# Gelu's table loaded by its own instruction behind the norm's exponential, with new written-out orders on four engines

## The chip, the cores and the metric

The kernel runs on the eight cores of one Trainium2 chip. Every core computes two of the sixteen samples by itself: nothing is exchanged between cores, and all of them run the same program on other data. The metric is the device time of the slowest core in microseconds (us). The kernel before takes 173.59 us, the median of 3 runs (173.39 to 173.62).

## The reference, cut to what matters

A sample is 256 tokens by 128 features. A conditioning vector gives shifts, scales and gates, and then two blocks run one after the other on each sample:

- The causal block: layer norm, scale and shift; 16 heads with keys of 8 and values of 64 features; causal softmax over 256 tokens; an output product; the gated residual x1.
- The local block: layer norm, scale and shift; then two layers (l = 0, 1) of: token shift, q, k and v for 8 heads of 64 features, q and k divided by their norms and turned by a rotary table, softmax within a window of 64 tokens and the one before, output product and residual; token shift, layer norm, two products w1 (a and g, 384 padded hidden features each), a * gelu(g), product w2, residual. The result is gated and added to x1.

Both the norms and the softmax need the functions exp and ln. Gelu is in another table of the activation engine, so that each of the four MLPs of a core (two samples by two layers) changes the table twice: to Gelu's and back.

## The kernel before, in words

All of the data stays in SBUF with features on the 128 partitions; the weights arrive by DMA in the first 25 us. TensorE (PE) makes all products and transposes, ScalarE (ACT) the exponentials, squares, Gelu and part of the copies out of PSUM, VectorE (DVE) the masked maxima, rotary products, sums, norms and the other copies, and GpSimd (POOL) multiplies probabilities by the inverse sums and adds the two halves of the rotary.

There is no loop over stages. Every engine has small machines (Python generators), each of which issues its instructions and stops at a `yield`. A string in `ORDER` (line 86) says which machine goes on next, one letter for one step, and `follow` (line 105) carries it out. The order in which an engine gets its instructions is thus written out by hand for each engine, and an engine works strictly in that order: an instruction that waits for a semaphore holds all that stand behind it. The letters:

- `a` and `b`: the sample 0 and the sample 1, each through start, values, enter, qkv(0), mlp(0), qkv(1), mlp(1) (`sequence`, line 111).
- PE: `s` scores of four causal heads or of four local ones (L436, L452), `t` the transposes of one job's probabilities (L468), `v` the products with the values (L488, L508).
- ACT: `e` the exponentials of one job (two in a causal job, L680; four in a local one, L688), `k` a copy of turned probabilities (L699), `c` a copy of the context (L706).
- DVE: `m` the masked maxima of a job (L848, L863), `r` inverse sums, `k` copies of turned probabilities (L883), `c` context copies (L901), `x` and `y` rotary products of the sample 0 and 1, two steps a product (L990, L273).
- POOL: `n` probabilities times inverse sums (L374, L380), `l` the rotary tables times q's and k's scales (L361, L363; four steps, and they wait for the DMAs of `tables` and `qks`), `a` and `b` the rotary sums (L388) and the keys' scaling (L394).

A step is named here by its letter and its number from 0 on its engine: PE s7 is PE's eighth step of scores. Jobs 0 to 31 are causal heads (sample 0, then 1); jobs 32 to 35 are local ones of sample 0 in layer 0, 36 to 39 of sample 1 in layer 0, 40 to 43 of sample 0 in layer 1 and 44 to 47 of sample 1 in layer 1. So e40, m40, n-step 24 and t40 belong to the same job. An `a` or `b` step has different numbers on different engines. On PE, a19 to a22 are the first products of qkv(0, layer 0); b40 to b45 are those of qkv(1, layer 1) in the order q/k 0, 1, 2, v 0, q/k 3, v 1; b46 to b49 transpose the rotated q and k of that layer. a51 to a54 and b50 to b53 are the output products (L587) in the last layer, a55 and a56 (b54, b55) the norm's two products (L517, L525), a57 to a59 (b56 to b58) the three steps of w1 (L647), a60 to a62 (b59 to b61) those of w2 (L653).

The MLP on ACT is the generator `mlp` in the scalar block: the norm (`ln`: square L713, then Ln L717 and Exp L719), then in one step the waits for w1 and three Gelus (L787), then a written load of the table `natural_log_exp_and_others` (L789). The load of Gelu's table is not in the text; the compiler puts it ahead of the first Gelu, and in the trace it has the Gelu's line. Three of the four MLPs wait for the first two steps of w1 ahead of all Gelus (`need("w1_ps", s, NHC * l + 2)`); the last (sample 1, layer 1, where `spread` is true) has its blocks in other PSUM banks, and does not.

ORDER for ACT runs other steps between the norm and Gelu: in sample 0's layer 0, after the norm's exponential come the other sample's v 1, norm 1 and two copies of rotated q and k (L776), and only then the Gelu step. In sample 1's layer 0 it is the same with the samples exchanged. In layer 1 of sample 0 the Gelu step stands right behind the exponential.

Of the kernel before, what the change touches and what calls it, by code (L numbers as in the profile page):

```python
# [80 lines left out]
def evac_by_vector(i):  # L81
# [3 lines left out]

ORDER = {
    "pe": (
        "aaaasaasatatatsbtbtvtbbtstbtbtstvtbtbtsvtaataatvtaaaatsatatstatatavtatatvtabbatatvtsatbbbavsbbbtbtbv"
        "tbbtbavaaabbaabbbaasabbaaasatatatvtbbvabbabbaaabbsbaabbbsbbbtbbbbbtstbvbtstvaataavtabatbvabbababaabb"
        "bbabb"),  # L90
    "act": (
        "aaaaaaeeeaeekeaeebebkeebbbbecbkeeeeeckeebeceekeceaeakeaeaeacakaeaeeceakaaacaeaecebbebbbbbbaabbbbaabb"
        "eeaeaeaaaabbaaaabaabebbebebbbebbbbbebeeeaaababbb"),
    "dve": (
        "aaammmmarmmarmmkrakmkrmmbmkrkbmkmrmmkbkrmmrkmmrkmbmkkmrkmarkrmmkmmarkmkxxkaaxraxxxakmmkxrmkxaarakakm"
        "kmrmrbkmrkbrckyykyybbcbyyabbbbyyabmaaamarmmrkarxxakxraxkcakxxcbaaxxabambbbmbmryybyybrbyybrmyybbkbbkr"
        "mmkrckmrkcmrkarckkacabaaabbbbbab"),
    "pool": (
        "nnnlnnnnllnnnlnnnanaaananaaannnnbbbbbbbbnnnanaaaaaaanbnbbnbbbbbnnnnn"),
}  # L100


# [51 lines left out]
def build(nc, xT_in, wmod_in, qk_in, wv_in, wo_a_in, wqkv_in, qks_in, wo_l_in, w1_in, w2_in, cols_in,  # L154
          masks_in, lnmats_in, tables_in, out):
    with ExitStack() as ctx:
# [134 lines left out]
        def spread(s, l):  # L291
            return (s, l) == (NS - 1, DEPTH - 1)

        def mlp_place(s, l, g, c):

            steps, _ = mlp_places(s, l)
            return next((ap, NHC * l + k + 1) for k, step in enumerate(steps) for gk, ck, ap in step if (gk, ck) == (g, c))
# [5 lines left out]
        def pieces(s, n):  # L303

            return [slice(t * P, (t + 1) * P) for t in range(NT)] if (s, n) == (0, 0) else [slice(0, T)]

        def upto(s, n, k=0):

            return sum(len(pieces(s, m)) for m in range(n)) + k + 1

        def at(s, n, k=0):

            if (s, n) == (0, 0):
                return (D0[k][:, 0:P], D1[k][:, 0:P])
            return (D0[s if n else 0][:, 0:T], D1[s if n else 0][:, 0:T])
# [346 lines left out]
        def _(act):  # L662
# [8 lines left out]
            def need(name, s, k):  # L671
                act.wait_ge(S[name][s], k)
# [37 lines left out]
            def ln(s, n):  # L710
                for k, cols in enumerate(pieces(s, n)):
                    need("ln_xc", s, upto(s, n, k))
                    A(sq[s][:, cols], at(s, n, k)[0], ACT.Square).then_inc(S["ln_sq"][s], 1)  # L713
                yield
                for k, cols in enumerate(pieces(s, n)):
                    need("ln_var", s, upto(s, n, k))
                    A(rstd[s][:, cols], at(s, n, k)[1], ACT.Ln, bias=bias[:, 0:1]).then_inc(S["ln_log"][s], 1)  # L717
                    need("ln_log", s, upto(s, n, k))
                    A(rstd[s][:, cols], rstd[s][:, cols], ACT.Exp, scale=-0.5).then_inc(S["ln_rstd"][s], 1)  # L719
                yield  # L720
# [58 lines left out]

            def mlp(s, l):  # L780
                yield from ln(s, 2 + l)
                if not spread(s, l):
                    need("w1_ps", s, NHC * l + 2)
                for c in range(NHC):
                    src, ready = mlp_place(s, l, 1, c)
                    need("w1_ps", s, ready)
                    A(gg[s][:, c, :], src, ACT.Gelu, bias=cols[:, l, 3 + NHC + c:4 + NHC + c]).then_inc(S["gg"][s], 1)  # L787
                yield
                nc.scalar.preload_act_table_set("natural_log_exp_and_others")  # L789
                yield  # L790

            follow("act", e=exps(), k=keeps(), c=ctx_keeps(),
                   a=sequence(0, start, values, enter, qkv, mlp), b=sequence(1, start, values, enter, qkv, mlp))

        @block.vector
# [298 lines left out]
```

## Time and profile before

| | |
|---|---|
| time of the runs shown | 173.59 us (173.39 to 173.62) |
| profiled execution, slowest core (0), first to last instruction | 171.8 us |
| spans of the eight cores | 170.6 to 171.8 us |
| granted TensorE clock of every core | 1.000 |
| busy: PE, DVE, ACT, POOL | 154.2, 129.8, 118.8, 76.1 us |
| Gelu table loads, loads back to exp and ln | 4 and 4, each 1283 ns |
| share of the chain that ended last: PE, DVE, ACT | 63%, 21%, 10% |

The span leaves out what lies before the first and behind the last instruction; the profile's page gives for this execution no other time of its own. The runs' median stands 1.8 us above this span. The page's second part divides the span into 40 slices of 4.3 us, one digit each, in tenths of busy time. A row of a timeline begins with start and duration in us, then engine, line, operation and tiles, how many instructions are merged, and in square brackets how long the engine stood idle before it and whose end released it.

### The profile page before, as it was taken

The numbers are of one execution on the slowest core, as the hardware profiler recorded it, in microseconds if no ns is written. First come the engines' busy times: TensorE is split into PE (matmuls) and PEld (weight loads), VectorE is DVE, ScalarE is ACT, GpSimd is POOL, SyncE is SP. The second block draws the span as 40 slices with busy tenths as digits, with TensorE's granted clock in tenths as the row PEclk, the third lists the DMA queues.
The fourth block names the chain that finished last, engine by engine and source line by source line (L and its number), as shares of the span: only waits on it lengthen the run. The fifth ranks groups of instructions, "written<-read, shape, count | busy, mean of one in ns | idle before, by whom it ended". The sixth has DMA issues, their size and how long they took to land.

```text
span 171.8 us, 3865 instructions; the slowest of 8 cores (170.6 to 171.8 us)
## 1 busy us (share of the span) xinstructions
PE 154.2 (90%) x1279; PEld 103.6 (60%) x1279; DVE 129.8 (76%) x497; ACT 118.8 (69%) x390; POOL 76.1 (44%) x98
## 2 busy tenths in 40 slices
PE   7998999999988999989788999988996579999993
PEld 5884565667643567755455765746752267867682
DVE  0368789973899985498997699967589968977553
ACT  2469899998466984956147997237699847653853
POOL 0003856694654798233227327551415766340000
DMA  5999910000000002000002000001100020000001
GB/s 96 241 351 324 310 47 0 4 0 0 2 4 0 4 17 48 0 6 0 0 0 61 4 0 0 4 0 30 35 4 0 0 61 4 0 0 6 0 0 61
DMA packets 3251, 7.39 MB, mean 43 GB/s; under 512 B 544, under 2 KB 1696, under 8 KB 3104
## 3 DMA queue, kind: packets, MB, share of 16 engines
q1 hardware_dynamic: 2800, 6.63, 13.3%
q10 hardware_dynamic: 432, 0.53, 1.2%
q8 instruction: 10, 0.16, 0.4%
q14 instruction: 9, 0.07, 0.1%
HBM read 5.84 MB, written 0.26 MB: 36 GB/s over the span
## 4 chain that ended last, share of the span: by engine, by line
PE 63%; DVE 21%; ACT 10%; issue 3%; POOL 1%; DVEq 0%; ACTq 0%
PE ps_t L468 9%; PE ps_d L604 7%; PE ps_d L587 7%; PE ps_v L488 7%; PE ps_d L647 4%; PE ps_v L413 4%; PE ps_s L436 4%; DVE rot L990 3%; DVE rot L273 3%; PE ps_d L630 3%; DVE probT L883 3%; PE ps_d L570 3%; DVE ss L959 3%; PE ps_s L452 3%; PE ps_d L517 2%
## 5 line engine op out<-in xcount | busy, mean ns | idle before, releaser
L374 POOL TENSOR_TENSOR prob_causal<-prob_causal,inv_causal 128x256 f32<-128x256 f32 (+1 forms) x32 | 25.7, 829 | 27.8 <-DVE inv_causal L890 27.8
L883 DVE COPY probT<-ps_t 128x384 f32<-128x384 f32 (+1 forms) x40 | 24.2, 604 | 8.4 <-PE ps_t L468 8.1
L680 ACT ACTIVATE prob_causal<-prob_causal,nmx_causal 128x128 f32<-128x128 f32 x64 | 28.3, 450 | 1.9 <-DVE nmx_causal L848 1.9
L380 POOL TENSOR_TENSOR prob_local<-prob_local,inv_local 128x512 f32<-128x512 f32 x16 | 16.7, 1041 | 27.7 <-DVE inv_local L894 27.7
L604 PE MATMUL ps_d<-w_qkv,hs 128*128 128x512 f32 x48 | 25.0, 616 | 4.0 <-DVE rot L273 3.7
L688 ACT ACTIVATE prob_local<-prob_local,nmx_local 128x128 f32<-128x128 f32 x64 | 24.8, 392 | 2.6 <-DVE nmx_local L863 2.6
L863 DVE CUSTOM_DVE_ANT_0 prob_local<-ps_s,masks,rn 128x128 f32<-128x128 f32 x64 | 18.4, 347 | 8.9 <-PE ps_s L452 8.9
L388 POOL TENSOR_TENSOR rot<-rot 128x512 f32<-128x512 f32 x16 | 20.4, 1272 | 3.8 <-DVE rot L273 3.6
L468 PEld LDWEIGHTS ps_t<-tables,prob_causal 128*128 128x128 f32 x96 | 10.3, 140 | 12.2 <-DVE probT L883 6.0
L468 PE MATMUL ps_t<-tables,prob_causal 128*128 128x128 f32 x96 | 16.9, 285 | 0.7 <-POOL prob_causal L374 0.5
L394 POOL TENSOR_TENSOR rot<-rot,rn 128x256 f32<-128x256 f32 x16 | 9.8, 614 | 17.4 <-DVE rn L977 16.9
L755 ACT ACTIVATE squares<-ps_d 128x512 f32<-128x512 f32 x16 | 9.5, 596 | 9.7 <-PE ps_d L604 6.4
L604 PEld LDWEIGHTS ps_d<-w_qkv,hs 128*128 128x128 f32 x48 | 7.8, 189 | 9.6 <-DVE rot L273 6.5
L776 ACT ACTIVATE qkT<-ps_d 128x512 f32<-128x512 f32 x16 | 8.8, 589 | 5.4 <-PE ps_d L630 5.4
L680 ACT ACTIVATION_READ_ACCUMULATOR prob_causal<-prob_causal,nmx_causal 128x1 f32 x64 | 12.5, 196 | 0.0
L688 ACT ACTIVATION_READ_ACCUMULATOR prob_local<-prob_local,nmx_local 128x1 f32 x64 | 12.2, 191 | 0.0
L488 PE MATMUL ps_v<-probT,rot 128*64 128x256 f32 (+1 forms) x128 | 12.2, 332 | 0.0
L647 PE MATMUL ps_d<-hT,w 128*128 128x256 f32 x42 | 11.1, 393 | 0.7 <-ACT rot L787 0.7
L990 DVE TENSOR_TENSOR rot<-ps_d,table 128x512 f32<-128x512 f32 x16 | 10.9, 682 | 0.7 <-ACT squares L755 0.7
L848 DVE CUSTOM_DVE_ANT_0 prob_causal<-ps_s,masks 128x128 f32<-128x128 f32 (+1 forms) x32 | 9.8, 352 | 1.6 <-PE ps_d L436 1.4
L273 DVE TENSOR_TENSOR rot<-ps_d,table 128x512 f32<-128x512 f32 x16 | 10.9, 682 | 0.0
L468 PE MATMUL ps_t<-tables,prob_local 128*128 128x128 f32 x64 | 10.1, 280 | 0.6 <-DVE probT L883 0.6
(122 smaller groups left out, 329.3 us busy)
## 6 DMA issues: line engine op xcount, KB each, us to landing
w_qkv<-in_wqkv SPq DMA_DIRECT2D x1, 1536.0 KB, 12.9
vl<-vl SPq DMA_DIRECT2D x8, 128.0 KB, 2.3
w<-in_w SPq DMA_DIRECT2D x1, 768.0 KB, 14.9
w_v<-in_wv SPq DMA_DIRECT2D x1, 512.0 KB, 7.6
w_oa<-in_wo_a SPq DMA_DIRECT2D x1, 512.0 KB, 8.5
w_ol<-in_wo_l SPq DMA_DIRECT2D x1, 512.0 KB, 13.5
w<-in_w SPq DMA_DIRECT2D x1, 384.0 KB, 15.8
tables<-in_tables SPq DMA_DIRECT2D x1, 320.0 KB, 8.2
```

The source lines that it names most:

```text
L273: engine.tensor_tensor(halves(rot2[s][:, n, :]), halves(DB[QB[n]][s])[:, :, :, ::-1], table[:, l, n % NT, 1].rearrange("p a (o b d) -> p a ...
L374: last = nc.gpsimd.tensor_tensor(p, p, inv[0][:, two, t:t + 1].broadcast_to(p.shape), ALU.mult)
L380: nc.gpsimd.tensor_tensor(p, p, inv[1][:, i % NR[1], :].rearrange("p (w b) -> p w b", b=1).broadcast_to(p.shape), ALU.mult).then_inc(norme ...
L388: nc.gpsimd.tensor_tensor(rot1[s][:, n, :], rot1[s][:, n, :], rot2[s][:, n, :], ALU.add).then_inc(S["l_added"][s], 1)
L468: last = nc.tensor.transpose(ps_t[:, b * P:(b + 1) * P], prob[m][:, i % NR[m], b * P:(b + 1) * P], ident)
L488: last = mm(ps_v[j * DV:(j + 1) * DV, cols], V[s][:, t, v:v + DV], probT[0][:, (c * QUAD + h) % NPT[0], of], start=t == 0, stop=t == 1)
L604: return mm(bank[s], hs[s][:, t * P:(t + 1) * P], w_qkv[:, l, c * UW:(c + 1) * UW], start=True, stop=True)
L647: last = mm(place, w_1[:, l, g, c * P:(c + 1) * P], hT[s][:], start=True, stop=True)
L680: A(p[:, cols], p[:, cols], ACT.Exp, scale=-1.0, bias=nmx[0][:, slot, t:t + 1], accum_out=sums[0][:, slot, t:t + 1]).then_inc(exped, 1)
L688: A(p[:, cols], p[:, cols], ACT.Exp, scale=-1.0, bias=nmx[1][:, slot, b:b + 1], accum_out=sums[1][:, slot, b:b + 1]).then_inc(exped, 1)
L863: last = V_.tensor_tensor_reduce(out=prob[1][:, slot, b * P:(b + 1) * P], in0=ps_s[:, j, p * T + t * P:p * T + (t + 1) * P], in1=mask_loca ...
L883: V_.tensor_copy(probT[m][:, i % NPT[m], :], ps_t[:, 0:n]).then_inc(kept, 1)
```

## The change

The activation engine's MLP gets one more step: the load of Gelu's table, an instruction of its own behind the norm's `ln`, and a `yield` after it. Each of ACT's four MLPs is thus five steps instead of four, and all later `a` and `b` steps of ACT have numbers one to two higher. The four order strings are new. Where the order of ACT is cut at the Gelu load, it stands in both layer 0 MLPs behind the same steps as Gelu before (the other sample's v 1, norm 1 and two q/k copies), directly ahead of Gelu; in layer 1 of both samples directly behind the norm's exponential. The written load back to exp and ln stood in sample 1's layer 0 behind two more copies of sample 0 (`b24 a36 a37 b25 e40`); now it follows Gelu directly (`b24 b25 b26 a37 a38 e40 e41`). No operation is added or taken away otherwise, and no amount of work changes; POOL's first step is now `l0`, and stood behind three `n` steps.

```diff
--- before.py
+++ after.py
@@ -85,18 +85,18 @@
 
 ORDER = {
     "pe": (
-        "aaaasaasatatatsbtbtvtbbtstbtbtstvtbtbtsvtaataatvtaaaatsatatstatatavtatatvtabbatatvtsatbbbavsbbbtbtbv"
-        "tbbtbavaaabbaabbbaasabbaaasatatatvtbbvabbabbaaabbsbaabbbsbbbtbbbbbtstbvbtstvaataavtabatbvabbababaabb"
+        "aaaasaaasatatstbtbtvtbbtstbtbtvstbtbtvtaataatsvtaaatastatatstatvtaatvtbbatbatatvatabtstaabvsbbbtbtbv"
+        "tbtbavbaaabbababbaasbabaaastatatvtavbbbbaabbaaabbsbaabbbsbbbtbbbtbbtvsbbatsvtataavtabtavbabbababaabb"
         "bbabb"),
     "act": (
-        "aaaaaaeeeaeekeaeebebkeebbbbecbkeeeeeckeebeceekeceaeakeaeaeacakaeaeeceakaaacaeaecebbebbbbbbaabbbbaabb"
-        "eeaeaeaaaabbaaaabaabebbebebbbebbbbbebeeeaaababbb"),
+        "aaaaaaeeeaeeakeeebebkecbbbbeekeeebecbekceeeeckeeeaeakeeaeeecaekeaacaakaaaacaaeceebbebbbbbbaabbbbaaab"
+        "beeeaeaaaaabbaaaabbbaaeebbbebbbbbbbebbeeeeaaaababbbb"),
     "dve": (
-        "aaammmmarmmarmmkrakmkrmmbmkrkbmkmrmmkbkrmmrkmmrkmbmkkmrkmarkrmmkmmarkmkxxkaaxraxxxakmmkxrmkxaarakakm"
-        "kmrmrbkmrkbrckyykyybbcbyyabbbbyyabmaaamarmmrkarxxakxraxkcakxxcbaaxxabambbbmbmryybyybrbyybrmyybbkbbkr"
-        "mmkrckmrkcmrkarckkacabaaabbbbbab"),
+        "aaammmmaramrmmmkarkmrkmmbmkrkbkmmrmmkrbkmkrmmbkmrkkrmmmmkarmkmmkmrakmmkrxxakrmmarxaxkrxxkaakaxaxakkm"
+        "kmrmrbkmkrbrkcbykyybcyybyabbybybabmaaamarmrkmrxxkrakackaxxcaxxbaxaxabambbbmbrmryybyybyybkrbbyybbkbmk"
+        "crmmkrmrckmrkarckkacbaaababbbbab"),
     "pool": (
-        "nnnlnnnnllnnnlnnnanaaananaaannnnbbbbbbbbnnnanaaaaaaanbnbbnbbbbbnnnnn"),
+        "lnnnnlnlnnnnnnnlnnnanaaaaaaannnnbbbbbbbbnnnnaaaaaaaanbnnbbbbbbbnnnnn"),
 }
 
 
@@ -779,6 +779,8 @@
 
             def mlp(s, l):
                 yield from ln(s, 2 + l)
+                nc.scalar.preload_act_table_set("gelu_and_others")
+                yield
                 if not spread(s, l):
                     need("w1_ps", s, NHC * l + 2)
                 for c in range(NHC):
```

## Rows read from the trace of the kernel before

**Rows 1.** The profile's page, part 2: PE's busy tenths in 40 slices.
```profile
PE   7998999999988999989788999988996579999993
```

**Rows 2.** Busy time of each engine by stretch: from:to, length, engines, PE clock, DMA.
```profile
17.00:31.00 14.00, 13.85 (x113) 8.24 (x110) 12.16 (x57) 13.34 (x50) 9.04 (x13) 1.00 0.33 113
127.00:141.00 14.00, 9.52 (x48) 4.95 (x52) 12.68 (x42) 10.97 (x42) 8.47 (x9) 1.00 0.08 19
```

**Rows 3.** Timeline of PE and ACT, 16 to 54 us: the gaps and scores s5.
```profile
16.71 0.52 PE L468 MATMUL ps_t<-tables,prob_causal 128*128 128x128 f32 x3 [0.53 <-POOL prob_causal L374]
...
35.41 0.38 PE L436 MATMUL ps_s<-raw 32*128 32x128 f32 x2
...
48.56 0.38 PE L436 MATMUL ps_s<-raw 32*128 32x128 f32 x2 [0.56 <-DVE nmx_causal L848]
...
53.27 1.12 PE L604 MATMUL ps_d<-w_qkv,hs 128*128 128x512 f32 x2 [0.65 <-DVE rot L273]
...
46.33 0.38 ACT L713 ACTIVATE sq<-ps_d 128x256 f32<-128x256 f32 x1 [1.35 <-PE ps_d L517]
```

**Rows 4.** DMA issue of qks and its landing; POOL's first product and table product.
```profile
qks<-in_qks SPq DMA_DIRECT2D x1, 128.0 KB, 7.5
...
3.77 0.71 SPq L336 DMA_DIRECT2D qks<-in_qks  x1
...
14.95 1.61 POOL L374 TENSOR_TENSOR prob_causal<-prob_causal,inv_causal 128x256 f32<-128x256 f32 x2 [14.07 <-DVE inv_causal L890]
```

**Rows 5.** Timeline, the first two Gelu loads and what follows the second.
```profile
94.16 1.28 ACT L787 ACT_TABLE_LOAD   x1 [0.29 <-PE ps_d L647]
...
120.14 1.28 ACT L787 ACT_TABLE_LOAD   x1 [0.30 <-PE ps_d L647]
...
125.11 0.34 DVE L863 CUSTOM_DVE_ANT_0 prob_local<-ps_s,masks,rn 128x128 f32<-128x128 f32 x1
...
125.67 0.48 DVE L1030 SCALAR_TENSOR_TENSOR yT<-ps_d,cols,y1T 128x256 f32<-128x256 f32 x1 [0.21 <-PE ps_d L653]
```

**Rows 6.** Timeline, the last two Gelu loads and what stands beside them.
```profile
157.89 1.28 ACT L787 ACT_TABLE_LOAD   x1 [2.59 <-PE ps_d L647]
...
159.58 1.21 ACT L787 ACTIVATE rot<-ps_d,cols 128x256 f32<-128x256 f32 x3 [0.40 <-PE ps_d L647]
...
162.91 0.42 ACT L719 ACTIVATE rstd<-rstd 128x256 f32<-128x256 f32 x1
163.34 1.28 ACT L787 ACT_TABLE_LOAD   x1
```

**Rows 7.** Timeline of ACT: q/k copies, load back, first squares of sample 1's layer 1.
```profile
123.94 1.09 ACT L776 ACTIVATE qkT<-ps_d 128x512 f32<-128x512 f32 x2 [1.29 <-PE ps_d L630]
125.04 1.28 ACT L789 ACT_TABLE_LOAD   x1
...
128.01 0.60 ACT L755 ACTIVATE squares<-ps_d 128x512 f32<-128x512 f32 x1
```

**Rows 8.** Timelines of DVE, POOL, ACT and PE, 134 to 146 us.
```profile
134.36 0.32 DVE L863 CUSTOM_DVE_ANT_0 prob_local<-ps_s,masks,rn 128x128 f32<-128x128 f32 x1
...
139.79 0.17 DVE L972 TENSOR_TENSOR rsq<-rn 128x16 f32<-128x16 f32 x1 [0.62 <-ACT rn L768]
...
142.45 0.62 POOL L394 TENSOR_TENSOR rot<-rot,rn 128x256 f32<-128x256 f32 x1
...
144.98 0.58 ACT L776 ACTIVATE qkT<-ps_d 128x512 f32<-128x512 f32 x1
...
145.61 1.10 PE L452 MATMUL ps_s<-qkT 64*64 64x128 f32 x32
```

**Rows 9.** The chain that ended last, in order of time: start, length, what; 140 to 159 us.
```profile
140.78 1.10 PE ps_s L452 x32
...
155.63 1.12 PE ps_v L508 x24
...
158.72 0.43 DVE y1T L1001
```

## The prediction

> **What bounds the kernel now.** I read the slices first: there the reader is to see that TensorE (PE) is at 9 or more in most of them, down to 8 or 7 at 47 to 56 us and 82 to 86 us, and falls to 6 and 5 only in slices 30 and 31, 129 to 137 us [rows 1]. Then the stretches: from 17 to 31 us PE works 13.85 of 14.00 us with ACT at 13.34, and from 127 to 141 us only 9.52 of 14.00 us, with DVE at 12.68 and ACT at 10.97 [rows 2]. So there are two regimes. Up to about 74 us PE is the bound and new orders can gain only its gaps; after it two samples' chains take turns through PE, ACT and DVE, and an order matters by what it lets a chain wait for. Last the timelines around each Gelu load and around the gaps [rows 3, 5 to 9].
>
> **The loads alone.** Nothing is added in work: four Gelu loads of 1.28 us were there and are there. What counts is where each starts. In layer 0 of either sample the load stood idle 0.29 and 0.30 us for the first step of w1 [rows 5]. The new order puts it behind the same four steps of the other sample, so it can start when they end: 0.29 and 0.30 us earlier, no more; the words "behind the exponential" are true in the code, not in these two stretches. Even that is cut. Behind it, DVE works through one job's maxima, three products a * gelu and the next job's maxima without a hole, until 125.45 (the last of the maxima: 125.11 + 0.34), while yT starts at 125.67 after 0.21 us of idle [rows 5]. With PE 0.30 earlier DVE becomes the later one, and yT gains 0.21, not 0.30. The same pattern stands in the first MLP, so 0.2 there: together 0.4 us.
>
> In layer 1 of sample 0 the load waited 2.59 us for w1, ended at 159.17, and Gelu still waited 0.40 us for w1's second step [rows 6]. The new load runs right behind the exponential and is wholly hidden; Gelu still starts at 159.58 by PE: nothing. In the last MLP the load is already behind the exponential (162.91 + 0.42, then 163.34) [rows 6]: nothing.
>
> The rule that speaks against the change stands in the Trainium skill, "ScalarE: Activation LUTs", What ACT_TABLE_LOAD costs: a switch is a load of about 1.28 us and a drain of about 1.38. Here the load begins 0.01 us behind the exponential's end [rows 6], so by the trace there is no drain; what the rule would do is the third rival.
>
> **The load back.** In sample 1's layer 0 the load back stood behind two q/k copies, 125.04 to 126.32, and ahead of e40 [rows 7]. ACT had been idle 1.29 us before the copies, waiting for PE [rows 7]. Now the load stands in that hole (the load at 120.14 [rows 5] with 1.28, and 1.21 for three Gelus as in [rows 6], ends at 122.63; + 1.28 = 123.91, and the copies began at 123.94), so that ACT is 1.28 us ahead from e40 on. The new order spends it on e41 (four exponentials, 1.55 us), ahead of the first squares of qkv(1, layer 1). The squares at 128.01 [rows 7] waited for PE, whose product comes 0.5 us earlier (0.4 from above, and 0.1 for the steps exchanged between 98 and 115 us: DVE's k29, k30 and c2 of sample 1 now stand ahead of two sums of sample 0, so that sample 1's y1T comes sooner, but warming products and transposes t36 and t37 delay PE ahead of them; the two nearly cancel); ACT is through with e41 at 127.6. Both give squares at 127.5 to 127.6: 0.45 us gained, and e41 out of the way.
>
> **127 to 151 us, the main term.** DVE bounds this stretch. Before, m43 (four maxima, 134.36 to 135.5) filled DVE's wait for the squares of q/k 3, and sums 2 (0.6 us) and the copy k32 (0.6) stood behind the rotary products, ahead of bound, norm and refine, whose first step starts at 139.79 after 0.62 us for ACT [rows 8]. The new order puts k32 and sums 2 into the wait and m43 behind refine, where DVE was idle anyway. That takes 1.2 us out ahead of refine; with the 0.5 from above, POOL scales the last keys at 140.8 instead of 142.45 [rows 8]. The scores s15 (145.61) waited for one more thing, ACT's copy at 144.98, which stood behind the exponentials e44 [rows 8]; these now stand behind it. On the other side PE does v12 (1.1 us) ahead of s14: s14 then starts at 140.3, 0.5 earlier than before (140.78) [rows 9], not more. Then two transposed blocks, the project step a51 and t43, and s15 starts at about 143.3 to 143.5, 2.1 to 2.3 us earlier. DVE has m44, m45, k35, m46, c5, k36 and m47 in a row behind it: m47, and the exponentials e47 behind it, come 2.1 us earlier. I take 2.1 us for this stretch with all before it, 1.6 by itself; its bounds are 0.4 (PE s14 and DVE's m44 to m47 set all that follows, and only the 1.28 us of ACT and nothing else is carried on) and 2.4.
>
> **The tail.** The chain goes t47, v15 (155.63), y1T of sample 1 (158.72) [rows 9]. t47 stands behind a56 before and ahead of it now, which would give v15 0.7 us more; but a57 of sample 0 stands ahead of b52 and gives it back: its norm comes only 2.1 earlier. From a57 on the orders are the same but for DVE's b28 ahead of a32 (0.87 us, in a wait) and b29 ahead of a35. Nothing more, 0.
>
> **Up to 98 us.** PE's gaps before 60 us are 0.53, 0.56 and 0.65 us [rows 3]. The first is a wait for POOL's n0; now a second product of values stands ahead of it (its 0.9 us fills the gap, and delays s1 by 0.9). The second, s7 for m27: the same by my count (m27 ends at 48.5 again). The third, a product that waits for DVE's rotary: v4 (1.45 us) now stands ahead of it, so the gap goes. Half of 1.2 us I take as gained, the other half as used up by new small gaps: 0.4 to 0.6, taken 0.4. Bounds: +1.0 (slower) and -1.7, all gaps. POOL's `l0` ahead of `n0` waits for qks, which lands at 3.77 + 7.5 = 11.3 us; its 1.06 us end at 12.4 and n0 starts at 14.95 [rows 4]: hidden by 2.5 us, and 1 us of each that it comes later than that is on the path.
>
> **Sum.** 0.4 (loads) + 0.1 (98 to 115 us) + 1.6 (127 to 151 us) + 0.4 (before 98 us) = 2.5 us off a span of 171.8: 169.3. The runs' median stands 1.8 above that span (173.59 - 171.8), so 171.1 us.
>
> **Rivals.**
> 1. The second half gives less: 127 to 151 us is bound by PE's own order (t42 and v12 ahead of s14) and by DVE's row of maxima, and the early orders give nothing. For it: v12 was idle filler between q/k transposes before, and now is on the path. Against: s14 wasn't what s15 waited for. Gain 0.4 + 0.1 + 0.4 = 0.9: 172.7 us.
> 2. Slower. s5 (35.41) [rows 3] moves behind v2, t13, t14, t15 and four projection steps, 1.45 + 3 x 0.45 + 4 x 0.43 = 4.1 to 4.5 us later, and so do the exponentials e20 to e23 (4 x 0.88 = 3.5 us on ACT), with the sample 0's square (46.33) behind them [rows 3]. By my count they end at 45.7, 0.6 ahead of that square. If ACT, which is at 13.34 of 14 us in the stretch before [rows 2], comes to them later, each us above 0.6 delays sample 0's norm and PE with it. It decides when they end 3.1 us later than counted, that is with all four behind the square's time: 0.6 us slower than now, 174.2 us. Against it: m20 to m23 no longer wait for turned slots and run in one row.
> 3. A table switch costs a drain, in rows: if the load back now delays q/k copies that came right after it (123.94) by 1.4 us, s13 and m42 follow by that, ahead of yT's successors, and the gain is 2.5 - 1.3 = 1.2: 172.4 us. The Trainium skill's page above has that figure. Against it: the row without a gap [rows 6].
> 4. It does nothing: gains at 127 us are swallowed by the in-order wait at a57, whose norm comes no earlier: 173.5 us.
>
> **How the numbers follow.** Forecast 171.1 us with chance 0.60, rival 1 (172.7) 0.20, rival 3 0.03, rival 4 (173.5, no change) 0.07, rival 2 (174.2, slower) 0.10. The range reaches from 169.9 (all early gaps gone) to 173.2, which takes in rivals 1 and 3 and leaves out 4, 2 and some 3 in 100 below. A measurement of this kernel can tell about 0.2% (0.35 us) from no change. Faster: 0.60 + 0.20 + 0.03 = 0.83; the same 0.07; slower 0.10.
>
> **What would show it.** The two layer 0 loads start with no idle before them, directly behind a q/k copy, and yT follows DVE's maxima, not PE. Sample 0's layer 1 load stands behind its exponential, with Gelu still waiting for PE. The load back at 122 us, and two jobs' exponentials in a row ahead of the squares. PE's busy share in slices 30 and 31 above 6 and 5. s15 no more than 3.2 us behind s14 (4.8 before [rows 8, 9]). PE without the gap at 53 us, and sample 1's x1T (L950) no later than before. It is wrong if that x1T comes later, or if s15 still waits for a copy behind exponentials.

## The result and the profile after

The changed kernel takes 173.12 us against 173.47 for the kernel before, medians of eight runs each on one chip: ratio 0.9976, with a 95% interval of 0.9965 to 0.9986. It is faster by about 0.35 us, just above what can be told from no change. Forecast were 171.1 us and 2.5 us gained: the sign came true and one seventh of the size. One of the eight runs of the kernel after took 177.13 us, with a lower granted clock on its longest core (0.980), and is left out of the ratio. The profiled execution of the kernel after spans 171.3 us on its slowest core (2), that of before 171.8.

From the page of the kernel after: busy time by engine, PE's slices, and the chain that ended last.

```profile
PE 153.6 (90%) x1279; PEld 102.9 (60%) x1279; DVE 133.8 (78%) x497; ACT 119.4 (70%) x390; POOL 76.3 (45%) x98
...
PE   7999899999979989997996989988996697899993
...
PE 45%; DVE 37%; ACT 9%; issue 6%; POOL 1%; DVEq 0%
```

Three things are to be seen. DVE is busy 133.8 us with 497 instructions, where the same 497 took 129.8 before: 4.0 us more with no work added. It lies in steps that read and write SBUF: in summed durations by group, the refine's products L974 and L976 take 2.4 us more together and the steps that write hs and hT 2.0 (where steps overlap, the busy time counts them once). DVE's share of the chain is 37%, from 21%. And PE's slices 30 and 31 are 6 and 6 (6 and 5 before, [rows 1]), but the three behind them read 9, 7, 8 where before had 7, 9, 9.

The same in two stretches of the kernel after (columns as in [rows 2]):

```profile
127.00:141.00 14.00, 10.71 (x73) 6.13 (x74) 13.40 (x39) 7.98 (x25) 8.92 (x10) 1.00 0.08 19
141.00:151.00 10.00, 8.36 (x130) 6.50 (x131) 8.92 (x44) 8.62 (x41) 5.33 (x6) 1.00 0.01 2
```

and the last of them in the kernel before:

```profile
141.00:151.00 10.00, 9.40 (x144) 7.33 (x136) 8.50 (x43) 6.47 (x29) 5.59 (x7) 1.00 0.01 2
```

From 127 to 141 us PE works 1.19 us more than before (10.71 against 9.52 [rows 2]), and from 141 to 151 us 1.04 less. The work came earlier and the end of it did not: gained and given back inside one layer. DVE has 22.32 of these 24 us busy, 21.18 before.

The loads, in ACT's timeline of the kernel after (answers to [rows 5 to 7]):

```profile
93.07 1.28 ACT L782 ACT_TABLE_LOAD   x1
...
118.58 1.06 ACT L776 ACTIVATE qkT<-ps_d 128x512 f32<-128x512 f32 x2
119.66 1.28 ACT L782 ACT_TABLE_LOAD   x1
120.96 1.20 ACT L789 ACTIVATE rot<-ps_d,cols 128x256 f32<-128x256 f32 x3
122.18 1.28 ACT L791 ACT_TABLE_LOAD   x1
123.47 1.09 ACT L776 ACTIVATE qkT<-ps_d 128x512 f32<-128x512 f32 x2
...
127.60 0.60 ACT L755 ACTIVATE squares<-ps_d 128x512 f32<-128x512 f32 x1
...
155.03 1.28 ACT L782 ACT_TABLE_LOAD   x1
158.94 1.20 ACT L789 ACTIVATE rot<-ps_d,cols 128x256 f32<-128x256 f32 x3 [2.63 <-PE ps_d L647]
```

No Gelu load waits any more. Both layer 0 loads follow a q/k copy directly; sample 0's last load is done 2.6 us before Gelu, which still waits for PE. Between load and neighbour lie 0.01 to 0.02 us, so a table switch costs the 1.28 us of its row here and nothing beside it.

Where time is won and lost is best read from a few products of DVE that end a phase. Starts in us, one profiled execution each, so differences under 0.2 say little:

| | before | after | load step only | new orders only | load and back |
|---|---|---|---|---|---|
| x1T, sample 1 | 74.41 | 74.46 | 74.44 | 74.52 | 74.48 |
| y1T, sample 1, layer 0 | 113.94 | 113.11 | 113.75 | 113.24 | 113.78 |
| yT, sample 1, layer 0 | 125.67 | 125.19 | 125.20 | 125.61 | 125.22 |
| y1T, sample 1, layer 1 | 158.72 | 158.07 | 158.31 | 158.41 | 158.32 |

### The profile page after: what moved, and what is told of

It reads as the page before. It is cut to its first block, busy times and chain, and to the rows that moved or that the text cites. A ratio compares the mean times of both kernels' runs of the same rounds, so it can differ in the third digit from the quotient of the medians.

```text
span 171.3 us, 3865 instructions; the slowest of 8 cores (170.1 to 171.3 us)
## 1 busy us (share of the span) xinstructions
PE 153.6 (90%) x1279; PEld 102.9 (60%) x1279; DVE 133.8 (78%) x497; ACT 119.4 (70%) x390; POOL 76.3 (45%) x98
## 4 chain that ended last, share of the span: by engine, by line
PE 45%; DVE 37%; ACT 9%; issue 6%; POOL 1%; DVEq 0%
PE ps_t L468 7%; DVE probT L885 6%; PE ps_v L413 5%; DVE rot L992 5%; PE ps_d L587 5%; DVE prob_local L865 4%; DVE rot L273 4%; PE ps_v L488 4%; DVE ss L961 4%; PE ps_s L436 4%; PE ps_d L647 3%; PE ps_d L570 3%; ACT prob_local L688 3%; DVE prob_causal L850 3%; PE ps_s L452 3%
## 5 line engine op out<-in xcount | busy, mean ns | idle before, releaser
L992 DVE TENSOR_TENSOR rot<-ps_d,table 128x512 f32<-128x512 f32 x16 | 10.8, 677 | 0.4 <-ACT squares L755 0.4
L468 PEld LDWEIGHTS ps_t<-tables,prob_local 128*128 128x128 f32 x64 | 7.0, 140 | 6.7 <-DVE probT L885 3.8
```

Of the source, the lines that this page charges most:

```text
L468: last = nc.tensor.transpose(ps_t[:, b * P:(b + 1) * P], prob[m][:, i % NR[m], b * P:(b + 1) * P], ident)
L992: V_.tensor_tensor(rot1[s][:, n, :].rearrange("p (a h d) -> p a h d", a=2, d=DH), DB[QB[n]][s].rearrange("p (a h d) -> p a h d", a=2, d=DH ...
```

## The experiments

Each was timed beside the kernel before, whose median was 173.48 to 173.51 us there. Traces of different kernels stand apart by more than their edits make: six kernels below with the same order up to 126 us have sample 1's yT between 124.59 and 125.22. Distances counted from yT are free of that. Steps are named by letter and number as above. A line with - is the order it had, a line with + the order it got.

**The load alone, and the orders alone.** The four orders of before, with the load as its own step directly ahead of Gelu where Gelu stands:

```diff
                 yield from ln(s, 2 + l)
+                nc.scalar.preload_act_table_set("gelu_and_others")
+                yield
```

> The orders of before, with only the Gelu load as a step of its own directly ahead of each Gelu step. My count of the loads: both layer 0 loads start with no idle before them (0.29 and 0.30 us sooner), Gelu with them, and each yT follows DVE's last maximum, 0.2 us sooner: 0.3 to 0.4 us less than the kernel before, 173.1 us. Rival (the orders give all back, and the loads were worth nothing on the path): 173.5 us.

173.13 us, 0.9977 [0.9968, 0.9986]. The other half, the new orders with the load left to the compiler ahead of the first Gelu:

```diff
-                nc.scalar.preload_act_table_set("gelu_and_others")
-                yield
```

> The new orders of all four engines without the load step: the compiler puts the load ahead of Gelu again. If the loads are worth 0.3 to 0.4 us and the orders nothing, this takes 173.4 to 173.5 us, and the two layer 0 loads wait 0.3 us for PE again. Rival: the orders alone give what was measured and the loads nothing: 173.1 us.

173.35 us, 0.9989 [0.9980, 0.9998]. So the load step alone brings all that the whole change brings, and the new orders, with 2.1 us of the forecast on them, bring 0.16 by themselves, barely clear of no change, and nothing beside the load. In the kernel with the orders alone, the two layer 0 loads waited 1.04 and 0.29 us for PE, not 0.3 each. What follows asks where their gain went.

**DVE's small steps beside POOL.** In the kernel after, two small steps of DVE's refine (128x16 elements) are long where a POOL product runs. From the timelines of the kernel after, DVE and POOL:

```profile
134.01 0.99 DVE L976 SCALAR_TENSOR_TENSOR rsq<-ss,rsq 128x16 f32<-128x16 f32 x1
...
138.54 0.62 DVE L974 TENSOR_TENSOR rsq<-rn 128x16 f32<-128x16 f32 x1
...
133.94 1.04 POOL L380 TENSOR_TENSOR prob_local<-prob_local,inv_local 128x512 f32<-128x512 f32 x1 [2.06 <-DVE inv_local L896]
```

The step of 0.99 us ends at 135.00, and POOL's product, which began 0.07 us ahead of it, at 134.98. Alone it takes 0.17. Such a DVE step, held until the POOL instruction beside it ends, is called a meeting below. The first edit moved POOL's job behind the rotary sums there, and did the same for a pair of steps at 49 us:

```diff
 DVE
-r11 a7
+a7 r11
 POOL
-n25 n26 b9 b10
+n25 b9 b10 n26
```

> The new kernel, with two POOL products moved off DVE's path: DVE does the inverse sums r11 behind the norm step a7 instead of ahead of it, and POOL does n26 behind the key scaling b9 instead of ahead. Theory 1 (DVE operations that read and write only SBUF stand still while a POOL operation runs): the shifted copies hs of sample 0 at 49 us take 0.4 us each again instead of 0.5 and 1.0, PE's wait of 0.56 us for them goes, and the refine step at 134 us takes 0.18 us instead of 0.99; 0.5 to 1.2 us less than the new kernel, 172.0 to 172.6 us. Rival (durations have nothing to do with POOL, or other waits are the bound behind them: r27 and the score banks): the durations stay, or they fall and the time stays at 173.1 us within 0.2.

173.57 us, 1.0005 [0.9996, 1.0014]: 0.45 slower than the kernel after. DVE, POOL and PE of this kernel:

```profile
138.75 1.18 DVE L974 TENSOR_TENSOR rsq<-rn 128x16 f32<-128x16 f32 x1
...
138.62 1.27 POOL L388 TENSOR_TENSOR rot<-rot 128x512 f32<-128x512 f32 x1
...
141.64 1.10 PE L452 MATMUL ps_s<-qkT 64*64 64x128 f32 x32 [0.71 <-DVE nmx_local L865]
...
52.38 0.52 PE L468 MATMUL ps_t<-tables,prob_causal 128*128 128x128 f32 x3 [1.19 <-POOL prob_causal L374]
```

The long step went from the first refine (0.17 again) to the second (1.18, from 0.62), because POOL's sum came there instead. At 49 us the same: DVE's two steps took 0.85 instead of 1.54 us, and PE waited 1.19 for the POOL product put behind them. Sample 1's x1T came at 75.17 instead of 74.46; 0.22 of that was there before the edit (sample 0's x1T at 44.77 and 44.55), so the pair at 49 us cost 0.49. From this x1T to sample 1's last y1T it is 83.68 us, and 83.61 in the kernel after: by these traces the exchange at 134 us gave nothing, and the loss is the other one's.

**The price of one such meeting.** The load and back kernel (further below) has before's orders, in which POOL's product n26 stands behind the rotary sums and the inverse sums r26 behind the refine b23. Both were exchanged:

```diff
 DVE
-b23 r26
+r26 b23
 POOL
-b9 b10 n26
+n26 b9 b10
```

> The run with both loads moved (orders of before), and one pair swapped: DVE does the inverse sums r26 ahead of refine 0 of sample 1, layer 1, and POOL its product n26 (1.04 us) ahead of the key scaling b9, so that n26 runs beside refine. Theory (a DVE operation with both inputs in SBUF stands still while a POOL product runs, and ends with it): one of refine's steps of 0.17 us takes 0.9 to 1.1 us, m43 and the rotary products behind it come 0.7 to 0.9 us later, and the time is 0.4 to 0.9 us above that run: 173.4 to 173.9 us. Rival (POOL and DVE don't touch each other): refine stays at 0.17 us a step and the time at 173.0 us.

173.26 us, 0.9986 [0.9977, 0.9994], against 173.02 without the edit. DVE, POOL and PE with it:

```profile
133.20 0.98 DVE L976 SCALAR_TENSOR_TENSOR rsq<-ss,rsq 128x16 f32<-128x16 f32 x1
...
138.44 0.17 DVE L967 TENSOR_SCALAR ss<-ss 128x16 f32<-128x16 f32 x1
...
133.11 1.04 POOL L380 TENSOR_TENSOR prob_local<-prob_local,inv_local 128x512 f32<-128x512 f32 x1 [0.36 <-DVE inv_local L896]
...
140.22 1.10 PE L452 MATMUL ps_s<-qkT 64*64 64x128 f32 x32 [0.63 <-ACT qkT L776]
```

and without:

```profile
133.59 0.17 DVE L976 SCALAR_TENSOR_TENSOR rsq<-ss,rsq 128x16 f32<-128x16 f32 x1
...
138.17 0.61 DVE L967 TENSOR_SCALAR ss<-ss 128x16 f32<-128x16 f32 x1
...
140.39 1.10 PE L452 MATMUL ps_s<-qkT 64*64 64x128 f32 x32 [1.07 <-ACT qkT L776]
```

The edit makes one step 0.81 us longer and, since POOL is done sooner, another 0.44 shorter (L967, 0.61 to 0.17). Counted from yT (124.84 and 125.22), s14 comes 15.38 us later in the one and 15.17 in the other: 0.21 us, as much as the medians differ (0.24). The two intervals overlap, so the size is weakly known; it is under the 0.4 to 0.9 us expected. It is the price of both changes together, not of the meeting alone: a meeting costs what of it nothing else takes back.

**All four repairs.** Two more edits on top of the first: m44 no longer behind the inverse sums r27, and v15 no longer in front of b51.

```diff
 DVE
-r27 m44
+m44 r27
 PE
-v15 b51 a57
+b51 v15 a57
```

> As the last, with two more moves: DVE's inverse sums r27 behind the maxima m44 instead of ahead (m44 stood 0.6 us for exponentials e43), and PE's project step b51 ahead of the product v15 instead of behind it (0.5 us on the last chain). If both waits are on the path as the trace has them, each gives 0.5 us beyond the last run: 171.2 to 171.7 us. Rival (another wait stands right behind each, m45 and the exponentials of jobs 44 and 45, or a57's norm): no more than 0.3 us beyond the last run.

173.80 us, 1.0019 [1.0010, 1.0027]. The chain in the kernel after had shown r27 as the wait ahead of m44 (below). With m44 in front of it, in this kernel PE waits elsewhere:

```profile
145.34 0.63 PE L468 MATMUL ps_t<-tables,prob_local 128*128 128x128 f32 x4 [1.10 <-POOL prob_local L380]
145.89 1.10 PE L452 MATMUL ps_s<-qkT 64*64 64x128 f32 x32
```

r27 feeds POOL's n27, n27 feeds t43, and t43 stands ahead of s15: s15 comes at 145.89, not earlier than 145.77 in the kernel of the first edit. b51 in front of v15 brought nothing either: a57 still waits 0.45 us for sample 0's hT, at 156.97.

**Load and back: the lowest median, by less than can be told.** Before's orders, the load step, and the load back directly behind Gelu as in the changed kernel:

```diff
 ACT, sample 1's layer 0
-b24 b25 a37 a38 b26
+b24 b25 b26 a37 a38
```

> The orders of before with the Gelu load step, and in sample 1's layer 0 the load back directly behind Gelu, ahead of the two q/k copies. By my prediction ACT is then 1.28 us ahead from e40 on, which alone is only worth what the first squares (128.0 us) waited for ACT, nearly nothing, as they waited for PE: 173.1 us, as with the load step alone, within 0.2. Rival (the exponentials of the local jobs set the pace behind): 0.3 us or more below the load step alone, 172.8 or less.

173.02 us, 0.9974 [0.9964, 0.9984]. That is the load alone (173.13) and the whole change (173.12) within what can be told, so the place of the load back is worth nothing that shows, though it gives ACT its 1.28 us from e40 on.

**m43 late, by itself.** The main step of the forecast on before's other orders: sums 2, k32 and the refine without m43 in their way, and the exponentials e43 behind the four `b` steps ahead of which they stood.

```diff
 DVE
-b23 r26 m43 y14 y15 b24 b25 k32 b26 b27 k33
+b23 r26 k32 b24 y14 y15 b25 b26 b27 m43 k33
 ACT
-e43 b33 b34 b35 b36 b37 e44
+b33 b34 b35 b36 e43 b37 e44
```

> The orders of before with the load step, and of the new orders only this: on DVE k32 and sums 2 into the wait for the squares where m43 stood, m43 behind the refine step; on ACT e43 behind the first two q/k copies. My prediction's step: refine comes 1.2 us sooner and with it the scores s14 and s15, 0.5 to 1.2 us less than the load step alone. Theory now (PE's scores s14 wait for the maxima m43, as the two score banks are used over and over, and m43 is behind refine): refine comes 1.2 us sooner, s14 starts at the end of m43, 0.0 to 0.4 us sooner than before, and the time is 173.1 us within 0.2.

173.62 us, 1.0009 [1.0000, 1.0018]: 0.5 slower than the load alone. The refine comes at 138.03, where before had 139.79 [rows 8]; counted from yT that is 1.17 us earlier, as expected. But:

```profile
138.03 0.60 DVE L974 TENSOR_TENSOR rsq<-rn 128x16 f32<-128x16 f32 x1 [0.62 <-ACT rn L768]
...
140.35 1.10 PE L452 MATMUL ps_s<-qkT 64*64 64x128 f32 x32 [1.18 <-DVE nmx_local L865]
```

s14 waits 1.18 us for DVE's maxima, the m43 that was put late, and stands 15.27 us behind yT where the load alone has 15.18. s15 comes 0.49 later, counted in the same way. Line 442 says so: `pe.wait_ge(maxed, NC + 2 * c)` lets s14, the scores of jobs 44 and 45, begin only when m0 to m43 are done, and s15 only when m45 is.

**m43 early in the changed kernel.** If that wait is all, m43 ahead of the refine, with v12 and t43 put behind the scores, should free s14 and s15 (both are moved at once, so the kernel doesn't tell m43's part from v12's):

```diff
 DVE
-y14 y15 b25 b26 k33 b27 m43 k34 c4 r27 m44 m45 k35 r28 m46
+y14 y15 b25 b26 m43 b27 k33 m44 r27 k34 m45 c4 k35 r28 m46
 PE
-b47 t42 v12 s14 b48 b49 a51 t43 s15 v13
+b47 s14 t42 b48 b49 v12 s15 t43 a51 v13
 POOL
-n25 n26 b9 b10
+n25 b9 b10 n26
```

> The new kernel with m43 between bound 1 and refine 1 (where DVE waits for ACT's norm), k33 behind refine, s14 ahead of t42 and v12 on PE, both last q/k transposes and s15 next, a51 behind s15, the maxima m44 and m45 ahead of k34 and c4, and POOL's n26 behind b9. If the score banks (each group of scores waits for all maxima before) are what held s14 and s15: s14 starts near 140.1 instead of 140.9 us and s15 near 144.0 instead of 145.0, and the time is 0.5 to 1.0 us below the new kernel: 172.1 to 172.6 us. Rival (the tail, with two samples through one PE, takes it back): 172.9 us or more.

173.82 us, 1.0009 [0.9988, 1.0030]; the wide interval holds no change from before, but not the gain expected. Both scores did come sooner, s14 at 139.66 and s15 at 144.32 (140.87 and 144.99 in the kernel after), and the end did not:

```profile
146.12 0.69 DVE L885 COPY probT<-ps_t 128x512 f32<-128x512 f32 x1 [0.99 <-PE ps_t L468]
...
146.81 0.32 DVE L865 CUSTOM_DVE_ANT_0 prob_local<-ps_s,masks,rn 128x128 f32<-128x128 f32 x1
```

With t43 behind s15, k35 waits 0.99 us for it on DVE, and m46, behind k35, starts at 146.81, 0.66 later than the 146.15 of the kernel after, though its scores were there 0.67 earlier (counted from yT, 0.41 later and 0.92 earlier).

**Scores early on before's orders.** The same idea on the load and back kernel, with e41 ahead of the squares and DVE's r24 and r25 around m42 too, as in the changed kernel (the core of it):

```diff
 PE
-b45 b46 b47 t41 s14 t42 b48 v12 b49 t43 s15 t44
+b45 t41 b46 b47 s14 t42 b48 b49 v12 s15 t43 t44
 ACT
-e40 b27 b28 e41 b29 e42 b30 b31 b32 e43 b33 b34 b35 b36 b37 e44 b38
+e40 e41 b27 b28 b29 e42 b30 b31 b32 b33 b34 b35 b36 e43 b37 b38 e44
 DVE
-b22 y12 y13 b23 r26 m43 y14 y15 b24 b25 k32 b26 b27 k33 r27 m44 m45 k34 r28 c4 k35 m46
+b22 y12 y13 k32 b23 r26 b24 y14 y15 b25 b26 m43 b27 k33 m44 r27 k34 m45 c4 k35 r28 m46
```

> The orders of before up to 126 us with the load step and the early load back, and behind it the order of the last run but for small differences (tail of PE as before). If the stretch before 126 us is worth the same in both orders, the same as the last run: 172.1 to 172.6 us. Rival: 172.9 us or more, as above.

175.40 us, 1.0104 [1.0086, 1.0122]. s14 starts at 138.98 (14.39 us behind yT; 14.22 in the kernel with m43 early, 15.68 in the kernel after), and then PE of this kernel stands still:

```profile
147.30 0.63 PE L468 MATMUL ps_t<-tables,prob_local 128*128 128x128 f32 x4 [2.14 <-POOL prob_local L380]
```

y1T of sample 0 comes at 153.0 instead of 150.5. The product it waits for is n28, which needs the sums of e44, and e44 stands behind the copy b38 here. The next kernel takes that exchange by itself.

**The copy ahead of e44.** My forecast had q/k's last copy taken from behind the exponentials as a pure gain. That exchange alone, on the load and back kernel:

```diff
 ACT
-e44 b38
+b38 e44
```

> The run with both loads moved, and ACT's exponentials e44 behind the last q/k copy instead of ahead of it. My prediction's step: s15 waits only for that copy and comes 1.4 us or more sooner, 0.5 to 1.4 us less time: 172.5 us or below. Theory now (s15 must wait for the maxima m45, and for t43, which waits for DVE's copy k34 behind m45): s15 starts 0.2 us sooner (145.0 for 145.2) and e44 comes 0.6 us later, 172.8 to 173.2 us.

174.41 us, 1.0059 [1.0047, 1.0071]: 1.4 us slower. ACT, DVE and PE with the edit:

```profile
144.02 0.60 ACT L776 ACTIVATE qkT<-ps_d 128x512 f32<-128x512 f32 x1 [1.04 <-PE ps_d L630]
144.52 0.40 ACT L688 ACTIVATE prob_local<-prob_local,nmx_local 128x128 f32<-128x128 f32 x1
...
146.20 0.18 DVE L896 RECIPROCAL inv_local<-sums_local 128x4 f32<-128x4 f32 x1 [1.94 <-ACT prob_local L688]
...
144.90 1.10 PE L452 MATMUL ps_s<-qkT 64*64 64x128 f32 x32
```

and without:

```profile
143.05 0.39 ACT L688 ACTIVATE prob_local<-prob_local,nmx_local 128x128 f32<-128x128 f32 x1
...
144.72 0.18 DVE L896 RECIPROCAL inv_local<-sums_local 128x4 f32<-128x4 f32 x1 [0.30 <-ACT prob_local L688]
...
145.22 1.10 PE L452 MATMUL ps_s<-qkT 64*64 64x128 f32 x32
```

s15 gains 0.32 us, 0.12 counted from yT (125.02 here, 125.22 without). The exponentials, which had run while the copy's product wasn't ready (ACT now idles 1.04 for it), start 1.47 later, and with them the inverse sums (1.48), n28, t44 and all behind: y1T of sample 0 stands at 151.72 against 150.50, which is 1.42 later counted from yT. e44 was on the path, and the exchange by itself is as large as 1.4 of the 2.4 us that the kernel before this one lost. Neither expectation had this size.

Two kernels followed that line. PE's t47 ahead of a56, and then also e41 ahead of the squares as in the changed kernel:

```diff
 PE
-a56 t47
+t47 a56
```

> As the last, and on PE the transposes t47 ahead of the norm's second product a56, as in the new order. If sample 0's norm (a56 to a57) and sample 1's context (t47 to v15) are equally late, moving one ahead delays the other: no more than 0.3 us to either side of the last run, 172.6 to 173.2 us. Rival (the chain through t47 and v15 alone sets the end, as the chain of waits says): 0.5 to 0.9 us less than the last run.

174.46 us, 1.0059. v15 did come sooner (156.07 against 156.46), but sample 1's y1T did not (159.68 and 159.55), because the w1 step that stands ahead of b52 now waits 0.45 us for hT.

```diff
 ACT
-e40 b27 b28 e41 b29 e42
+e40 e41 b27 b28 b29 e42
 DVE
-m42 r24 y8 y9 b20 y10 y11 b21 r25
+r24 m42 r25 y8 y9 b20 y10 y11 b21
```

> As the last, with ACT's e41 directly behind e40 and ahead of the first squares of qkv(1, layer 1), and DVE's r24 ahead of m42 and r25 behind it. The time ACT has from the early load back is then used: if the exponentials of that stretch are on the path, 0.2 to 0.5 us less than the last run; theory now (DVE's rotary products and sums from 128 to 137 us set the pace, ACT has idle time there): the same within 0.15 us.

174.53 us, 1.0060: e41's place is worth nothing here either.

## Why the prediction was right or wrong

**The loads, 0.4 us: right.** 93.07 and 119.66 are directly behind the copy, and yT follows DVE's maxima without idle, as said in place of PE's wait of [rows 5]. The load step alone measured 0.38 us, with 0.47 at sample 1's yT in the table. The two later loads brought nothing, as said.

**The load back: right in place, worthless in time.** Load back at 122.18 (forecast 122.63), copies at 123.47, squares at 127.60 (forecast 127.5 to 127.6). What the lead of ACT was to be used for is the next term.

**98 to 115 us, 0.1: more than forecast, then lost.** Sample 1's y1T came at 113.11, 0.64 ahead of the load alone, yet both have yT at 125.2. The two copies behind that y1T take 0.56 and 0.66 us in the kernel after and 0.28 and 0.29 with the load alone, together 0.65 more: they stand beside the POOL sum of 112.71 and the scaling of 114.05. That this alone took the lead is my reading of the two timelines, since no kernel isolated it.

**127 to 151 us, 1.6: the step that failed.** From yT to y1T of sample 1 it is 33.05 us before and 32.88 after: 0.17. The chain in the kernel after, in order of time (start, length, what):

```profile
139.54 0.35 DVE prob_local L865
...
140.75 1.66 ACT prob_local L688 x8
142.44 0.06 DVE inv_local L896
...
142.59 0.35 DVE prob_local L865
```

Read downward it is m43, e43, r27, m44 with m45, and then s15. PE and ACT of the kernel after:

```profile
139.79 1.12 PE L508 MATMUL ps_v<-probT,vl 128*64 128x128 f32 x24
140.87 1.10 PE L452 MATMUL ps_s<-qkT 64*64 64x128 f32 x32
...
144.99 1.10 PE L452 MATMUL ps_s<-qkT 64*64 64x128 f32 x32 [0.49 <-DVE nmx_local L865]
...
143.79 0.40 ACT L688 ACTIVATE prob_local<-prob_local,nmx_local 128x128 f32<-128x128 f32 x1
```

and m44 in the kernel before:

```profile
141.95 0.35 DVE L863 CUSTOM_DVE_ANT_0 prob_local<-ps_s,masks,rn 128x128 f32<-128x128 f32 x1 [0.89 <-PE ps_s L452]
```

Two terms of my working held in part. Sums 2 and k32 left the wait ahead of the second refine, and it started at 138.54, 1.25 us earlier than in [rows 8], where 1.7 had been counted with the lead from above; POOL's last scaling came at 141.64, not 140.8. And ACT's copy no longer held s15 (the copies start at 142.59, s15 at 144.99). Three waits make up what s15 missed:

1. s14 late, 0.57 us (140.87, not 140.3). I had counted on the lead of the squares reaching PE. It was gone at DVE's last rotary product, which started at 136.33 (136.17 before): sums 2 and k32 had filled m43's room, and a meeting stood in the first refine (item 4). PE's transposes follow that product, then t42 and v12, and s14 stands behind v12 without idle. So in this kernel PE did not wait for m43 here. But m43, which I had put "behind refine, where DVE was idle anyway", ended at 140.72 and would have held s14 to nearly the same time; in the m43 late kernel, without v12 in front, it did (1.18 us), and in the first edit's kernel too (0.71).
2. The score banks, 0.4 to 0.6 us. I had s15 follow the transposes, a51 and t43, 3.0 to 3.2 us behind s14. It waits for m45. Before, m44 began 1.17 us behind s14's start (141.95 against 140.78), m44 and m45 take 2.26 us, and s15 of the kernel after starts 0.14 behind their end: 3.57 us.
3. r27 ahead of m44, 0.55 us. With m43 late, e43 is late, r27 waits 0.52 us for it, and m44 stands behind r27: it began 1.72 us behind s14's start, not 1.17. Taking r27 away showed the same exponentials behind another wait, t43's for POOL. So the cost is e43's lateness, not r27's place.

Together that is 1.5 to 1.7 us, the distance from the forecast 143.3 to 143.5 to 144.99. It is an account of starts in one trace; what each is worth alone was not measured. Two more things weren't in my working:

4. The meetings of DVE and POOL: 0.82 us (0.99 against 0.17) at 134.01 and 0.45 at 138.54. Before had one of 0.45, at 138.55. I priced each DVE step by its duration before. The price on the path can be less: 0.24 us was measured for a meeting of 0.81 that took 0.44 off another.
5. e44's place. I counted the copy ahead of it as a gain on s15 with no loser; on before's other orders it costs 1.4 us alone. In the changed kernel it cost nothing: e44 needs the whole of m44, which ended at 143.75, and started at 143.79. That is 0.35 later than before (143.44), and the lateness is m44's.

s15 came at 144.99, 0.62 earlier than in [rows 8] where 2.1 to 2.3 were forecast, and 4.12 us behind s14 where I had set 3.2 as the mark. Of that lead 0.64 is left at y1T of sample 0 (150.25 against 150.89), of which 0.4 had come in with the loads. Of the two signs that I had named for being wrong, neither showed (x1T of sample 1 0.05 us later, s15 behind maxima and not a copy), so neither tested this term; the distance of s14 and s15 did.

**Before 98 us, 0.4: failed.** PE's three gaps of [rows 3] are gone and others stand in their place, in the kernel after (one more, of 0.60 us, at 48.08):

```profile
46.51 0.55 PE L468 MATMUL ps_t<-tables,prob_causal 128*128 128x128 f32 x3 [0.33 <-DVE probT L885]
...
50.61 1.12 PE L604 MATMUL ps_d<-w_qkv,hs 128*128 128x512 f32 x2 [0.56 <-DVE hs L917]
...
49.01 1.54 DVE L917 TENSOR_SCALAR hs<-xn,mods 64x256 f32<-64x256 f32 x2
...
48.75 1.66 POOL L374 TENSOR_TENSOR prob_causal<-prob_causal,inv_causal 128x256 f32<-128x256 f32 x2 [1.95 <-DVE inv_causal L892]
```

x1T of sample 1 stands at 74.46, 74.41 before. The last gap is a meeting again: DVE's two hs steps take 1.54 us, 0.85 before, beside POOL's product, which r11's new place ahead of a7 releases just then. The first edit's kernel removed it and paid with a wait of 1.19 us for POOL, so taking that wait away only made a longer one. "Half gained, half used up by new small gaps" was a guess without a row behind it, and measured zero. My reading is that what PE waits for there comes from DVE and POOL, and neither got less to do.

**The tail, 0: right in size.** v15 had a lead of 1.16 us (154.47 against 155.63 [rows 9]), and y1T came 0.65 earlier. The forecast had a57 give the difference back by waiting for sample 0's norm. In this kernel a57 doesn't wait: b51, which stood ahead of v15 before, stands behind it now and takes 0.54. Where b51 or t47 stood in front (the kernels of all four repairs and of t47), a57 did wait, 0.45 us for sample 0's hT, and the end gained nothing.

**The rivals.** Rival 1 (172.7) had the right place: PE's v12 does stand between t42 and s14, DVE's row of maxima does bound, and the early orders gave nothing. It came out 0.4 too low, as its 0.4 for 127 to 151 us measured 0.17 and its 0.1 for 98 to 115 us was lost again. Rival 4 (173.5) was as near in time and wrong in its mechanism, since the loads do pay. Rival 2's count held: s5 started at 39.48 (4.07 later), e20 to e23 ended 0.7 ahead of the square, which stood at 46.22 and waited for PE. Its price was summed wrongly: with 0.6 us of slack, 3.1 us of delay cost 2.5, and 171.1 + 2.5 is 173.6, not 174.2. Rival 3's drain is not in any row. The range, 169.9 to 173.2, just holds the median, and that is luck: it reached so far up for the sake of rivals 1 and 3, and neither the main term nor its bound of 0.4 was met.

The Trainium skill, "SBUF — State Buffer", section "SBUF: two separate sides", has the rule behind item 4: a DVE operation in a two-port mode, or with two SBUF inputs beside a GpSimd operation that reads SBUF, and the GpSimd operation exclude each other for the whole instruction, and the later one waits fully. The rows agree (a step begun 0.07 us behind POOL's product ends 0.02 behind it), and DVE's reads from PSUM beside POOL keep their time: L992 takes 677 ns on average after and L990, the same step, 682 before. By group, in the kernel before and after (mean ns behind the busy time), the second step of refine with two SBUF inputs, and the hs step with one:

```profile
L974 DVE SCALAR_TENSOR_TENSOR rsq<-ss,rsq 128x16 f32<-128x16 f32 x8 | 1.4, 176 | 0.3
...
L915 DVE TENSOR_SCALAR hs<-xn,mods 64x255 f32<-64x255 f32 x2 | 0.8, 417 | 0.1
```

```profile
L976 DVE SCALAR_TENSOR_TENSOR rsq<-ss,rsq 128x16 f32<-128x16 f32 x8 | 2.9, 368 | 0.3
...
L917 DVE TENSOR_SCALAR hs<-xn,mods 64x255 f32<-64x255 f32 x2 | 1.4, 719 | 0.1
```

**What stays open.** How much of DVE's 4.0 us lies on the path in all is not settled: two meetings were moved, and one came back at another place, the other as a wait of PE. So are the single prices of items 1 to 3, and whether some order keeps s15 at 144.3 and t43, e43 and e44 in time as well; none of the nine kernels that moved steps there beat the load alone.

## What to carry to other kernels

In a hand-ordered pipeline, a move that removes a visible wait pays only if every consumer of what was moved back is followed too: the scores that need its bank, the exponentials and sums, POOL's product and the transposes behind it. Price DVE's small SBUF steps not by their own rows but by what POOL will be running at their new time. And split a change into its instruction and its reordering: here the one added step gave as much as the whole change.

## What the runs showed of the hardware that was not expected

DVE steps with one SBUF tensor as input are held by POOL's products too: the hs steps (L917) went from 0.85 to 1.54 us for a pair, and the copies behind y1T (L924, L925) from 0.28 and 0.29 to 0.56 and 0.66. Not every step between SBUF tensors is held: the sums of squares (L961), a reduction that reads and writes SBUF, took 0.65 to 0.69 us in all its sixteen places, also at 135.13 beside POOL's step of 135.36. A step of 16 elements a partition took as long as 1.18 us, seven times its own 0.17, and in the four meetings of these small steps that were read it ended 0.02 to 0.04 us behind the POOL instruction beside it. And the switch of ACT's table showed no cost beside its own 1.28 us in the rows before and after.
